# Matmuls with unread results on TensorE, from the start of a conv-attention hybrid kernel to its first exponentials

## The chip, the cores and the metric

The program runs on the 8 cores of one Trainium2 chip, four cores on each of two dies. Every core has TensorE (PE, the matrix engine), VectorE (DVE), ScalarE (ACT), GpSimd (POOL) and SyncE (SP, which issues DMAs). The time is the device time of the slowest core, in microseconds, as a median over runs. The trace shown is that of the slowest core of one profiled execution, core 7.

## What is computed

Eight images of 128 channels and 32x32 pixels go through a convolutional attention with 4 heads of 32 channels, then through a token attention with 64 heads of 2 channels, then through a mixture of 8 small networks. Only the first part is touched by the change:

```python
def _L0_conv_ref(input, bn_gamma, bn_beta, bn_mean, bn_var, dw_w, pw_w, out_w, out_b):
    scale = (bn_gamma * jax.lax.rsqrt(bn_var + EPS) * dw_w)[None, :, None, None]
    shift = (bn_beta * dw_w)[None, :, None, None]
    x = (input - mean) * scale + shift
    qkv = jnp.einsum('oc,bchw->bohw', pw_w, x)
    qkv = qkv.reshape(b, n_head, head_dim * 3, h, w)
    q, k, v = jnp.split(qkv, 3, axis=2)
    attn = jnp.einsum('bnchw,bncyx->bnhwyx', q, k) * (1.0 / np.sqrt(head_dim))
    attn = jax.nn.softmax(attn, axis=-1)          # over x, one row of 32 keys
    out = jnp.einsum('bnhwyx,bncyx->bnchw', attn, v).reshape(b, c, h, w)
    out = jnp.einsum('oc,bchw->bohw', out_w, out) + out_b[None, :, None, None]
    return out + input
...
x = _L0_conv_ref(x, ...)
t = _to_tokens(x)
t = t + _L1_attn_ref(_ln_t(t), ...)
t = t + _L1_ffn_ref(_ln_t(t), ...)
```

## The kernel before

Each engine has its own program, written out by hand, and the engines wait for each other on semaphores. An engine runs its instructions in the written order; a wait holds up everything behind it on that engine.

**The start.** SP issues the DMAs of the first image `X[:, 0]`, of the four weight tensors into `WR`, and then of the other images; ACT issues six small vectors. POOL builds `ident`, `centre_w` and `mean_w`. TensorE waits for `ident` (`const_set` 2) and for the vectors, turns the vectors (L1009), waits for the weights (`w_loaded`), turns eight weight tiles (L1013) and makes one product of two of them (L1015). ACT then copies the turned weights out in six steps (L767 to L775, `w_copied` 1 to 6). TensorE makes three bias columns (L1021) after the first of these, and the projections of image 0, `prepare(0)` to `prepare(2)`, after the sixth: q and k (L1037, two 128x512 float32 products each) and v (L1033). ACT copies q and k out (L793, L795), converts both to bf16 (L808, L810), copies v out (L786) and then one bias column (L820, which raises `w_copied` to 7).

**The raw scores.** The main loop runs over steps `t` from -8 to the end. The scores of a step are made twice: once "raw", in bf16, eight steps ahead (`raw(u, 0)` and `raw(u, 1)` with `u = t + 8`, L1059), from which a maximum per row group is taken; and then in float32 with the maximum subtracted (`scores0(t)`, L1080 and L1084), followed on ACT by the exponentials (L867). For each `u`, ACT copies the first half of the raw scores out (L841), DVE compares it with the second half (L1460) and reduces further (L1433, L1438). The results sit in a ring of three pairs of PSUM banks: the first half of `u` takes the place that the second half of `u - 2` had, so TensorE waits for DVE's L1460 of `u - 2` there, and the second half of `u` takes that of the first half of `u - 1`, which ACT's L841 frees.

In the eight steps with `t < 0` there is only the raw part. One step before the exponentials, `t = -2`, TensorE also turns the first maxima (`moves`, L1174), and at `t = START = -8` the parameters of the later network (L1157). From `t = 0` on each step has scores, raw scores, sums (L1099) and, from `t = 4`, the weighted values (L1118); the projections of the next image (L1037 again) come in at `t` = 1, 3 and 9 of each image.

**PSUM bank 7** holds the bias columns first and then, from the first L1099 on, the sums. Bank 5 is free until `prepare(2)`.

Of the kernel before, what the change touches and what calls it, by code (L numbers as in the profile page):

```python
# [14 lines left out]
P = 128  # L15
# [65 lines left out]
def spreads(t):  # L81

    g = (t - L_SPREAD) // SUB
    return g if t >= L_SPREAD and (t - L_SPREAD) % SUB == 0 and g < NSTEP else None
# [8 lines left out]
def moves(t):  # L93

    g = (t + L_MOVED) // SUB
    return g if (t + L_MOVED) % SUB == 0 and 0 <= g < NSTEP else None
# [8 lines left out]
def centres(t):  # L105

    h = t - CENTRED_FROM
    return h if 0 <= h < 2 * DRAINED else None
# [161 lines left out]
def hybrid_kernel(nc, a, out):  # L270
# [7 lines left out]
    with ExitStack() as ctx:  # L278
        def sb(name, shape, dt=F32):
            return ctx.enter_context(nc.sbuf_tensor(name, shape, dt))  # L280

        def sem(name):
            return ctx.enter_context(nc.semaphore(name))

        X = sb("X", [P, B, T])
        Yall = sb("Yall", [P, B, T])
        WT = sb("WT", [P, 9 * P])
        ident = sb("ident", [P, P])
        mean_w = sb("mean_w", [P, P])
# [48 lines left out]
        def half(ap, th):  # L338
            return ap[:, th * HALF:(th + 1) * HALF]
# [71 lines left out]
        def bank(k, n=1):  # L411
            return ps[:, k * HALF:(k + n) * HALF]
# [15 lines left out]
        def wt(what):  # L428
# [9 lines left out]
        const_set, eps_set, w_turned, w_copied, param_step, param_sd = [sem(n) for n in (  # L438
            "const_set", "eps_set", "w_turned", "w_copied", "param_step", "param_sd")]
# [48 lines left out]
        def wait(eng, s, v):  # L488
            if v > 0:
                eng.wait_ge(s, v)  # L490
# [7 lines left out]
        def pair(kind, n):  # L498

            return bank(2 * (items.index((kind, n)) % 3), 2)  # L500

        def pair_free(pe, kind, n):

            i = items.index((kind, n)) - 3
            if i < 0:
                return
            kind, n = items[i]
            if kind == "centred":
                CA.after(pe, (f"xc{n % 2}", n // 2))
            else:  # L510
                read = {"prep": b_prep_copied, "first": b_seen, "second": b_both, "scores": b_exp, "spread": b_spr}[kind]
                pe.wait_ge(read, n + 1)
# [492 lines left out]
        @block.tensor  # L1005
        def _(pe):
            pe.wait_ge(const_set, 2)
            pe.wait_ge(vectors_loaded, len(VECTORS) * INC)
            pe.transpose(bank(7)[:, 0:len(VECTORS)], PRv[0:len(VECTORS), :], ident[0:len(VECTORS), 0:len(VECTORS)])\  # L1009
                .then_inc(w_turned, 1)  # L1010
            pe.wait_ge(w_loaded, 4 * INC)
            for k in range(8):
                mm = pe.transpose(ps[:, k * P:(k + 1) * P], WR[:, k, :], ident[:, :])  # L1013
# [1 line left out]
            mm = pe.matmul(bank(6)[:, 0:P], WR[:, 3, :], centre_w[:, :], start=True, stop=True)  # L1015
            mm.then_inc(w_turned, 1)

            pe.wait_ge(bn_ready, 1)
            pe.wait_ge(w_copied, 1)
            for k in range(3):  # L1020
# [27 lines left out]
            def raw(u, half_of_keys):  # L1048

                k, duo = u // 2, u % 2  # L1050
                b, at = k // (2 * STEPS), k % (2 * STEPS) * P
                kind, made = (("first", b_first), ("second", b_second))[half_of_keys]
                pair_free(pe, kind, u)
                if at == 0 and half_of_keys == 0:
                    pe.wait_ge(b_halved, 2 * (b + 1))
                o = pair(kind, u)
                for n in range(2):
                    rows = slice(D0 * (2 * duo + n), D0 * (2 * duo + n + 1))
                    mm = pe.matmul(half(o, n), qh[b % 2][rows, at:at + P], half(kh[b % 2][rows], half_of_keys),  # L1059
                                   start=True, stop=True)  # L1060
                mm.then_inc(made, 1)

            def scores0(t):

                g, p = t // SUB, t % SUB
                b, q = g // STEPS, g % STEPS
                if p == 0:
                    pe.wait_ge(b_guard, g + 1)
                    if t == 0:
                        pe.wait_ge(const_set, CONSTANTS)  # L1070
                        pe.wait_ge(eps_set, 3 + NH0 - 1)
                pair_free(pe, "scores", 2 * t)
                pair_free(pe, "scores", 2 * t + 1)
                at = q * QS
                for s in range(2):
                    key = (2 * p + s) * P
                    for n in range(NH0):
                        rows = slice(D0 * n, D0 * (n + 1))
                        o = half(pair("scores", 2 * t + n // 2), n % 2)[:, s * QS:(s + 1) * QS]
                        pe.matmul(o, kf[b % 2][rows, key:key + P], qf[b % 2][rows, at:at + QS], start=True, stop=False)  # L1080
                    for n in range(NH0):
                        rows = slice(D0 * n, D0 * (n + 1))
                        o = half(pair("scores", 2 * t + n // 2), n % 2)[:, s * QS:(s + 1) * QS]
                        mm = pe.matmul(o, minus_same[rows], guards[b % 2][rows, at:at + QS], start=False, stop=True)  # L1084
                        if s == 1 and n % 2:
                            mm.then_inc(b_qk, 1)

            def sums0(t):

                g, p = t // SUB, t % SUB  # L1090
                if p == 0:
                    wait(pe, b_rec, g)
                if t == 0:
                    pe.wait_ge(w_copied, 7)
                pe.wait_ge(b_exp, 2 * t + 2)
                for s in range(2):
                    e = E0[:, (2 * t + s) % (2 * RING), :]
                    for n in range(NH0):
                        mm = pe.matmul(bank(7)[H * n:H * (n + 1), 0:QS], same[:, :], e[:, n * QS:(n + 1) * QS],  # L1099
                                       start=p == 0 and s == 0, stop=p == SUB - 1 and s == 1, skip_group_check=True)  # L1100
                mm.then_inc(b_sum, 1)
# [34 lines left out]
            for t in range(START, END):  # L1136
                u = t + L_RAW
                if u < NPAIR:
                    raw(u, 0)
                if spreads(t) is not None:  # L1140
                    g = spreads(t)
                    pair_free(pe, "spread", g)
                    pe.wait_ge(b_rec, g + 1)
                    o = pair("spread", g)
                    for n in (0, 2, 1, 3):

                        rows = slice(n // 2 * 2 * H, (n // 2 + 1) * 2 * H)
                        mm = pe.matmul(o[:, n * QS:(n + 1) * QS], spread[rows, n, :], rec[rows], start=True, stop=True)
                    mm.then_inc(b_spread, 1)
                if 0 <= t < NPAIR:  # L1150
                    scores0(t)
                if u < NPAIR:
                    raw(u, 1)
                if t == START:
                    pe.wait_ge(params_loaded, len(PARAMS) * INC)
                    pe.wait_ge(w_copied, 6)
                    pe.transpose(bank(6)[:, 0:NFP], PRr[0:NFP, :], ident[0:NFP, 0:NFP]).then_inc(w_turned, 1)  # L1157
                if 0 <= t - L_SUM < NPAIR:
                    sums0(t - L_SUM)
                if t in PREPARED:  # L1160
                    prepare(PREPS.index(PREPARED[t]))
                if 0 <= t - L_PV < NPAIR:
                    weighted0(t - L_PV)
                if moves(t) is not None:

                    g = moves(t)
                    pe.wait_ge(b_max, 2 * (g + 1))
                    if g == 0:
                        pe.wait_ge(param_step, PARAM_STEPS - 1)
                        pe.wait_ge(const_set, CONSTANTS)  # L1170
                    if t < L_PV:
                        wait(pe, b_guard, g)
                    for n in range(2):
                        mm = pe.matmul(bank(6)[:, QS + n * P:QS + (n + 1) * P], maxima[:, (2 * g + n) % 4, :], identb,  # L1174
                                       start=True, stop=True)
                    mm.then_inc(b_moved, 1)
                if centres(t) is not None:
                    centred(centres(t))
# [14 lines left out]
            for i, it in enumerate(ITEMS):  # L1193
# [27 lines left out]
                if image:  # L1221
                    for b in images[-1:]:
                        CA.after(pe, ("dsd", b))
                    for t in range(NT):
                        mm = pe.matmul(bank(5)[:, t * NT:(t + 1) * NT], s[:, t * P:(t + 1) * P], mean_w[:, 0:NT],
                                       start=True, stop=True)
# [3 lines left out]
                    for t in range(NT):  # L1230
                        mm = pe.matmul(bank(6, 2)[:, t * P:(t + 1) * P], x[:, t * P:(t + 1) * P], wt("v1"),
                                       start=True, stop=True)
# [91 lines left out]
            for n in range(2 * NE + LAG):  # L1324
# [12 lines left out]
                if n == GATES[0]:  # L1337

                    TD.after(pe, "ln1")
                    for b in range(B):  # L1340
                        mm = pe.matmul(bank(7)[:, 0:NE], Yt[:, b * OWN:(b + 1) * OWN], Wr[:, :], start=b == 0,
                                       stop=b == B - 1)
# [4 lines left out]
                if n == GATES[2]:  # L1347
# [3 lines left out]
                    for e in range(NE):  # L1351
                        mm = pe.matmul(bank(6, 2)[:, e * OWN:(e + 1) * OWN], sel[0:NE, e, :], wT[0:NE, :],
                                       start=True, stop=True)
                    TP.done(mm, "wb")
                    for th in range(2):
                        for b in range(B // 2):
                            mm = pe.matmul(bank(4 + th)[:, b * OWN:(b + 1) * OWN], bo[:, :], wT[0:NE, :], start=b == 0,
                                           stop=False, skip_group_check=True)
# [358 lines left out]
```

## Time and profile before

| | us |
|---|---|
| median of 3 runs (lowest, highest) | 1230.25 (1228.83, 1231.19) |
| time of the profiled execution | 1229.04 |
| span of its slowest core, 7 | 1227.2 |
| spans of the other cores | 1217.4 to 1224.3 |
| TensorE busy in that span | 1060.6 (86%) |
| VectorE busy | 856.5 (70%) |
| ScalarE busy | 835.7 (68%) |
| raw scores of image 0 begin, core 7 | 24.7 |
| first float32 scores begin, core 7 | 41.8 |
| first exponentials begin, core 7 | 44.4 |

The span runs from the first to the last instruction of the core; the profiled execution's own time is 1.8 us more. PE is the time of matmuls, PEld that of loading their stationary operand, which can lie beside a matmul. One float32 product is two records in the trace, so two 128x512 products are "x4". The granted clock is the share of TensorE's full 2.4 GHz that the chip let through: 1.00 or 0.50, which is 1.2 GHz; a value between the two is a stretch with both. The chain of waits is followed back from the last instruction; a piece on it is one whose end released the next.

### The profile page before, as it was taken

Reading aid. Unit: us, or ns where it says so; the run is one execution under the profiler, and the core shown is the slowest. Engines: PE = TensorE matmul, PEld = TensorE weight load, DVE = VectorE, ACT = ScalarE, POOL = GpSimd, SP = SyncE. Lnnn points to the kernel's source line nnn. Section 1 sums busy time; section 2 is a strip of 40 time slices with the busy share of each in tenths; the row PEclk is TensorE's granted clock in tenths of the full one; section 3 lists DMA queues with packets and bytes.
Section 4 is the critical chain, followed back from the end, with each engine's and each line's share of the span. In section 5 each row is a group of like instructions: output and inputs, shape, how many; then the busy total and the mean of one; then the engine's idle time right before and its main releaser. Section 6 shows DMA issues by size and latency. Waiting matters only on the chain.

```text
span 1227.2 us, 27975 instructions; the slowest of 8 cores (1217.4 to 1227.2 us)
## 1 busy us (share of the span) xinstructions
PE 1060.6 (86%) x11923; PEld 516.5 (42%) x11923; DVE 856.5 (70%) x1392; ACT 835.7 (68%) x889; POOL 109.9 (9%) x137
## 2 busy tenths in 40 slices
PE   6779888889798898898889899987688999999798
PEld 3345455455354454454454453454122332323343
DVE  1577788789779689688788956699844554547634
ACT  4676757666667666766766652655788998989462
POOL 2000000000000000000000000274400303031200
PEclk9699989899989898999998999978788999989999
DMA  5000000000000000000000000045641313221000
GB/s 156 2 1 2 2 2 2 1 2 2 2 1 2 1 2 2 2 2 1 2 2 2 2 2 1 1 119 196 235 114 45 86 51 87 57 70 52 15 1 18
DMA packets 39783, 41.14 MB, mean 34 GB/s; under 512 B 15254, under 2 KB 34004, under 8 KB 39660
## 3 DMA queue, kind: packets, MB, share of 16 engines
q1 hardware_dynamic: 37600, 38.44, 10.5%
q8 instruction: 95, 1.56, 0.5%
q0 software_dynamic: 2048, 0.91, 0.4%
q14 instruction: 28, 0.23, 0.1%
q10 hardware_dynamic: 12, 0.00, 0.0%
HBM read 22.02 MB, written 17.29 MB: 32 GB/s over the span
## 4 chain that ended last, share of the span: by engine, by line
PE 34%; DVE 31%; ACT 17%; issue 11%; SPq 4%; DMA 2%; POOL 0%; DVEq 0%; ACTq 0%; POOLq 0%
DVE arena L1422 13%; ACT arena L904 10%; DVE arena L1460 6%; PE ps L1080 5%; PE ps L1099 4%; DVE arena L1453 4%; PE ps L1118 3%; PE ps L1037 3%; ACT arena L841 3%; SPq L571 3%; PE ps L1033 2%; DVE arena L1433 2%; PE ps L1270 2%; PE ps L1059 2%; PE ps L1250 2%
## 5 line engine op out<-in xcount | busy, mean ns | idle before, releaser
L1422 DVE TENSOR_TENSOR arena<-arena 128x1024 f32<-128x1024 f32 x256 | 310.6, 1219 | 11.5 <-ACT arena L847 11.4
L904 ACT ACTIVATE arena<-ps 128x1536 f32<-128x1536 f32 x192 | 260.5, 1579 | 25.2 <-PE ps L1250 18.5
L867 ACT ACTIVATE arena<-ps 128x1024 f32<-128x1024 f32 x256 | 248.6, 1028 | 26.3 <-PE ps L1084 25.1
L1460 DVE TENSOR_TENSOR arena<-ps,arena 128x1024 bf16<-128x1024 f32 x128 | 156.2, 1221 | 139.2 <-PE ps L1059 135.9
L841 ACT ACTIVATE arena<-ps 128x1024 bf16<-128x1024 f32 x128 | 130.6, 1022 | 122.5 <-PE ps L1059 87.7
L1567 DVE TENSOR_TENSOR arena<-arena,mask 128x128 f32<-128x128 f32 x512 | 117.6, 292 | 128.0 <-ACT arena L904 128.0
L1099 PE MATMUL ps<-arena,same 128*32 128x256 f32 x2048 | 150.8, 416 | 52.0 <-DVE arena L1453 52.0
L1080 PE MATMUL ps<-arena 32*128 32x256 f32 x2048 | 168.7, 398 | 14.1 <-ACT arena L841 8.0
L1270 PE MATMUL ps<-arena 128*9 128x512 f32 (+7 forms) x2048 | 166.3, 423 | 6.6 <-DVE arena L1567 6.6
L1118 PE MATMUL ps<-arena 128*32 128x256 f32 x2048 | 144.4, 402 | 1.9 <-ACT Yall L852 1.1
L1059 PE MATMUL ps<-arena 32*128 32x512 bf16 x512 | 103.9, 403 | 27.3 <-ACT arena L841 20.1
L1080 PEld LDWEIGHTS ps<-arena 32*128 32x128 f32 x2048 | 96.2, 186 | 41.9 <-issue 31.6
L1250 PE MATMUL ps<-Yall,arena 51*128 51x512 bf16 (+7 forms) x768 | 92.3, 300 | 24.3 <-ACT arena L904 13.9
L1099 PEld LDWEIGHTS ps<-arena,same 128*32 128x32 f32 x2048 | 56.2, 114 | 113.7 <-DVE arena L1453 61.0
L1118 PEld LDWEIGHTS ps<-arena 128*32 128x32 f32 x2048 | 67.3, 116 | 61.2 <-issue 20.1
L1250 PEld LDWEIGHTS ps<-Yall,arena 51*128 51x128 bf16 x768 | 37.0, 96 | 124.1 <-ACT arena L904 60.1
L1084 PE MATMUL ps<-arena,minus_same 32*128 32x256 bf16 x1024 | 88.9, 270 | 0.0
L1433 DVE TENSOR_TENSOR arena<-arena 128x1024 bf16<-128x1024 bf16 (+2 forms) x192 | 87.7, 457 | 0.2
L1059 PEld LDWEIGHTS ps<-arena 32*128 32x128 bf16 x512 | 24.8, 92 | 114.5 <-ACT arena L841 56.8
L701 POOL MEMSET arena<- 128x1024 f32 x1 | 1.9, 1938 | 735.5 <-PE ps L1118 735.5
L1270 PEld LDWEIGHTS ps<-arena 128*9 128x9 f32 x2048 | 37.9, 90 | 52.4 <-DVE arena L1567 30.2
L1453 DVE RECIPROCAL arena<-ps 128x256 f32<-128x256 f32 x32 | 56.1, 1754 | 5.3 <-PE ps L1099 5.3
(210 smaller groups left out, 1063.5 us busy)
## 6 DMA issues: line engine op xcount, KB each, us to landing
arena<-kst SPq DMA_DIRECT2D x128, 96.0 KB, 2.3
kst<-arena SPq DMA_DIRECT2D x8, 768.0 KB, 3.8
X<-in_x SPq DMA_DIRECT2D x8, 512.0 KB, 10.1
kst<-arena SPq DMA_DIRECT2D x8, 512.0 KB, 4.8
attn<-arena SPq DMA_DIRECT2D x120, 18.0 KB
kst<-arena SPq DMA_DIRECT2D x8, 256.0 KB, 4.8
qst<-arena SPq DMA_DIRECT2D x12, 128.0 KB, 2.5
Yall<-qst SPq DMA_DIRECT2D x48, 24.0 KB
```

The costliest lines, as they stand in the source:

```text
L841: act.activation(seen[u // 2 % 2][:, 2 * (u % 2):2 * (u % 2) + 2, :].rearrange("p n k -> p (n k)"), pair("first", u), ACT.Copy).then_inc(b ...
L867: act.activation(slots[:, 2 * duo:2 * duo + 2], pair("scores", 2 * t + duo).rearrange("p (n s q) -> p n s q", n=2, s=2), ACT.Exp, scale=SC ...
L904: act.activation(ring[:, u % 4, c * BPC * HALF:(c + 1) * BPC * HALF], bank(BPC * (f % 2), BPC), ACT.Exp).then_inc(d_exp, 1)
L1059: mm = pe.matmul(half(o, n), qh[b % 2][rows, at:at + P], half(kh[b % 2][rows], half_of_keys), start=True, stop=True)
L1080: pe.matmul(o, kf[b % 2][rows, key:key + P], qf[b % 2][rows, at:at + QS], start=True, stop=False)
L1099: mm = pe.matmul(bank(7)[H * n:H * (n + 1), 0:QS], same[:, :], e[:, n * QS:(n + 1) * QS], start=p == 0 and s == 0, stop=p == SUB - 1 and s ...
L1118: mm = pe.matmul(bank(6)[D0 * n:D0 * (n + 1), 0:QS], V0[b % 2][:, v:v + D0], e[:, n * QS:(n + 1) * QS], start=p == 0 and s == 0, stop=p == ...
L1250: mm = pe.matmul(o, Kt[u % 4][row:row + QP, j * P:(j + 1) * P], Qt[q % 3][row:row + QP, b, :, OWN_T * j:OWN], start=True, stop=True)
L1270: mm = pe.matmul(o, V1[:, b, j, VS * (4 * s + g):VS * (4 * s + g + 1)], ring[:, (2 * p + g // 2) % 4, at:at + n], start=j == 0, stop=j == ...
L1422: dve.tensor_tensor(e, e, spread_r[g % 2], ALU.mult).then_inc(b_norm, 1)
L1460: dve.tensor_tensor(v, pair("second", u), v, ALU.max).then_inc(b_both, 1)
L1567: dve.tensor_tensor(v, v, m, ALU.min).then_inc(d_mask, 1)
```

## The change

Only TensorE's program changes. Products whose result nobody reads are put in four places: 12 of `ident` with itself before the wait for the vectors, 4 before the wait for the weights, 4 before the wait for the bias input (all into bank 5), and, in each of the eight steps with `t < 0`, three products of `mean_w` with half of image 0 (128x512, float32, into bank 7) behind the second half of the raw scores. These last wait for `w_copied` 7, since bank 7 holds the bias column until then.

```diff
             pe.wait_ge(const_set, 2)
+            for _ in range(12):
+                pe.matmul(bank(5)[:, 0:P], ident[:, :], ident[:, :], start=True, stop=True)
             pe.wait_ge(vectors_loaded, len(VECTORS) * INC)
             pe.transpose(bank(7)[:, 0:len(VECTORS)], PRv[0:len(VECTORS), :], ident[0:len(VECTORS), 0:len(VECTORS)])\
                 .then_inc(w_turned, 1)
+            for _ in range(4):
+                pe.matmul(bank(5)[:, 0:P], ident[:, :], ident[:, :], start=True, stop=True)
             pe.wait_ge(w_loaded, 4 * INC)
...
             mm.then_inc(w_turned, 1)
 
+            for _ in range(4):
+                pe.matmul(bank(5)[:, 0:P], ident[:, :], ident[:, :], start=True, stop=True)
             pe.wait_ge(bn_ready, 1)
             pe.wait_ge(w_copied, 1)
...
                 if u < NPAIR:
                     raw(u, 1)
+                if t < 0:
+                    pe.wait_ge(w_copied, 7)
+                    for _ in range(3):
+                        pe.matmul(bank(7), mean_w[:, :], half(X[:, 0, :], 0), start=True, stop=True)
                 if t == START:
                     pe.wait_ge(params_loaded, len(PARAMS) * INC)
```

TensorE's program at the start, before: the vectors (L1009), the weights (L1013, L1015), the bias columns (L1021) and the projections of q and k (L1037) and of v (L1033).

```order
L1005 UNCONDITIONAL_BRANCH
L1009 MATMUL ps<-ident,arena 128x6
L1013 MATMUL ps<-ident,arena 128x128 x8
L1015 MATMUL ps<-centre_w,arena 128x128
L1021 MATMUL ps<-CV,arena 128x1 x3
L1037 MATMUL ps<-X,WT 128x512 x4
L1033 MATMUL ps<-WT,X 128x128 x8
```

The same place in the changed kernel, whose lines are numbered four to six higher; the new rows are those that read `ident` alone.

```order
L1005 UNCONDITIONAL_BRANCH
L1009 MATMUL ps<-ident 128x128 x12
L1011 MATMUL ps<-ident,arena 128x6
L1014 MATMUL ps<-ident 128x128 x4
L1017 MATMUL ps<-ident,arena 128x128 x8
L1019 MATMUL ps<-centre_w,arena 128x128
L1023 MATMUL ps<-ident 128x128 x4
L1027 MATMUL ps<-CV,arena 128x1 x3
L1043 MATMUL ps<-X,WT 128x512 x4
L1039 MATMUL ps<-WT,X 128x128 x8
```

Nothing has changed places; each new group stands ahead of a wait, and what waits there is behind it.

TensorE's program in the eight steps ahead of the exponentials, before: the last products of the start, the raw scores (L1059), the turned parameters (L1157), the turned maxima (L1174) and the first float32 scores (L1080).

```order
L1046 MATMUL ps<-PT,centre_w 128x1
L1059 MATMUL ps<-arena 128x512 x4
L1157 MATMUL ps<-ident,arena 128x80
L1059 MATMUL ps<-arena 128x512 x24
L1174 MATMUL ps<-arena 128x128 x2
L1059 MATMUL ps<-arena 128x512 x6
L1080 MATMUL ps<-arena 128x256 x4
```

The same in the changed kernel, where L1065 are the raw scores, L1163 the new products, L1184 the turned maxima and L1086 the float32 scores; the end of the stretch is shown.

```order
L1065 MATMUL ps<-arena 128x512 x4
L1163 MATMUL ps<-X,mean_w 128x512 x3
L1184 MATMUL ps<-arena 128x128 x2
L1065 MATMUL ps<-arena 128x512 x4
L1163 MATMUL ps<-X,mean_w 128x512 x3
L1065 MATMUL ps<-arena 128x512 x2
L1086 MATMUL ps<-arena 128x256 x4
```

The raw scores of one step and of the next, which stood in one row, now have three new 128x512 products between them, eight times in all, and the first float32 scores stand behind the last of these.

## Rows read from the trace of the kernel before

**Rows 1.** Chain of waits, the start: start us, length us, what.

```profile
2.73 6.59 DMA arena<-in_L_attn_w_proj
9.37 1.97 PE ps L1013 x8
...
12.44 1.41 PE ps L1021 x6
13.86 6.50 PE ps L1037 x8
20.39 1.11 ACT arena L795
...
25.30 0.06 ACT CV L820
```

**Rows 2.** Raw-score stretch: length, busy PE, PEld, DVE, ACT, POOL (records), granted clock, DMA.

```profile
24.70:42.00 17.30, 9.42 (x42) 1.83 (x43) 14.18 (x24) 10.40 (x15) 0.00 (x0) 0.55 0.00 0
```

**Rows 3.** Chain of waits, the first float32 scores, sums and projections.

```profile
40.46 1.23 DVE arena L1460
...
41.83 1.23 PE ps L1080 x8
...
44.38 0.05 ACT arena L867
...
46.35 1.24 PE ps L1080 x8
...
48.87 0.43 PE ps L1059 x2
...
50.76 1.93 PE ps L1037 x4
...
57.81 0.61 PE ps L1080 x8
...
59.08 0.24 PE ps L1059 x2
59.32 1.00 PE ps L1099 x16
60.32 1.93 PE ps L1037 x4
```

**Rows 4.** Stretches of 2 us, columns as in rows 2.

```profile
14.00:16.00 2.00, 2.00 (x3) 0.97 (x4) 0.11 (x2) 0.00 (x0) 0.00 (x0) 1.00 0.97 330
...
26.00:28.00 2.00, 0.95 (x4) 0.23 (x6) 1.59 (x4) 1.19 (x2) 0.00 (x0) 0.58 0.00 0
...
48.00:50.00 2.00, 2.00 (x22) 0.72 (x18) 0.66 (x1) 1.10 (x2) 0.00 (x0) 0.50 0.00 0
50.00:52.00 2.00, 2.00 (x15) 0.87 (x8) 1.30 (x3) 0.84 (x1) 0.00 (x0) 0.94 0.00 0
```

**Rows 5.** TensorE in order of time, later in the run: 128x512 and 128x128 float32.

```profile
772.33 1.02 PE L1133 MATMUL ps<-Yall,WT 128*128 128x512 f32 x2
773.18 1.02 PE L1134 MATMUL ps<-X,centre_w 128*128 128x512 f32 x2
...
807.62 3.78 PE L1231 MATMUL ps<-WT,X 128*128 128x128 f32 x16 [1.44 <-DVE arena L1514]
...
815.88 2.03 PE L1231 MATMUL ps<-WT,X 128*128 128x128 f32 x16
```

**Rows 6.** All engines in order of time, the first 40 us.

```profile
1.24 0.29 POOL L661 TENSOR_SCALAR_AFFINE_SELECT ident<-ident 128x128 f32<-128x128 f32 x1 [0.23 <-POOL ident L660]
...
7.47 0.24 PE L1009 MATMUL ps<-ident,arena 6*128 6x6 f32 x1 [7.47 <-DMA arena<-in_L_conv_out_b]
...
37.50 0.39 PE L1174 MATMUL ps<-arena 128*128 128x128 bf16 x2 [0.89 <-DVE arena L1438]
```

**Rows 7.** Spans and mean granted clock of the shortest and the longest core.

```profile
core 0: 1217.4 us, clock 0.937
...
core 7: 1227.2 us, clock 0.930
```

**Rows 8.** Core 7, a stretch of 100 us, columns as in rows 2.

```profile
700.00:800.00 100.00, 90.30 (x754) 41.95 (x746) 68.07 (x71) 49.86 (x75) 13.01 (x9) 1.00 0.00 1
```

## The prediction

> **What bounds the kernel now.** I read the chain of waits first, for the start and the first exponentials, then the granted clock in short stretches, then TensorE in order of time for the price of each new product. The change touches only the first 42 us of TensorE's program, so all that matters is which engine is late there.
>
> The start is one chain: the last weights land at 9.3, then TensorE's L1013 and L1015 (9.37 to 11.80), ACT, L1021, the projections L1037 (6.50 us for 8 records), and from 20.39 ACT alone up to L820, which ends at 25.36 and raises `w_copied` to 7 [rows 1]. In the raw stretch, 24.7 to 42, DVE is busy 14.18 us of 17.30 and TensorE 9.42 [rows 2]; its last link is DVE's L1460, which ends at 41.69 and lets TensorE start the first float32 scores at 41.83 [rows 3]. That is 1.8 us of DVE work per step, with ACT in its gaps; TensorE waits. From 41.83 on TensorE is the chain: scores, then the exponential L867 at 44.38, the next scores at 46.35, sums, and L1037 at 50.76 [rows 3].
>
> The clock needs care. The granted column says 1.00 in 14:16, falls in 26:28 (mean 0.58) after a stretch of short raw products with waits, is 0.50 in 48:50 and rises in 50:52 (0.94) while TensorE is busy without a gap [rows 4]. So half rate (1.2 GHz) ran from about 26.3 to 50.2, 23.9 us. But in 14:16 the pace contradicts the column: L1037's 8 records take 6.50 us, 0.81 each [rows 1], while 4 records of the same form take 1.93 at 60.32, 0.48 each [rows 3], and by the starts of two later groups, 772.33 and 773.18, a 128x512 float32 product (two records) takes 0.85 [rows 5]. So TensorE ran at half rate in L1037, and the column shows 1.00 only because no change of rate had been recorded yet. The change wants both slow stretches at full rate, 2.4 GHz.
>
> **The start, part by part.** `ident` is ready at 1.53 [rows 6]. A 128x128 float32 record costs 3.78/16 = 0.236 us in one group and 2.03/16 = 0.127 in a later one [rows 5]; these are half and full rate. The first 12 products are 24 records: 3.0 to 5.7 us, done by 7.2, ahead of L1009 at 7.47 [rows 6]: free, in the wait for the vectors. The next 4, 8 records from about 7.7, take 1.0 to 1.9 us and end between 8.7 and 9.6; L1013 started at 9.37, so at most 0.2 late. The last 4 start at about 11.3 behind L1015 and end at 12.3 to 13.3; L1021 started at 12.44, so 0 to 0.9 late. In return, at full rate: L1037 takes 8 x 0.43 + 0.2 = 3.6 instead of 6.5, that is -2.9; L1013 and L1015, 10 records and 2.43 us, could give 0.9 more, and L1021 some of its 1.41. I take L1037 at full rate throughout and 0.2 for what comes before it, net of the delay: **-3.1**. Ends: -0.6 if the clock rises only halfway through L1037 and L1021 is 0.9 late; -3.9 if all of it is at full rate. From L1037's end to `w_copied` 7 there are 4.97 us of ACT's chain (20.39 to 25.36), unchanged, so this term goes through. `w_copied` 7 then comes at about 22.3.
>
> **The raw steps.** Three 128x512 products are 3 x 0.85 = 2.55 us at full rate, and TensorE runs them in order between the raw scores of one step and the next. Around them stand the raw scores, 0.24 for each half (59.08 to 59.32) [rows 3], and the drain of a float32 product before the next bf16 ones, 0.2 (1.93 minus 4 x 0.43). A step is then 2.55 + 0.7 = 3.25 us, above DVE's 1.8, so the three products do not fit in TensorE's waits: **TensorE becomes the bound of the eight steps**, and DVE and ACT wait for it. From `w_copied` 7 to the first float32 scores: 8 x 2.55 = 20.4, seven times 0.7 = 4.9, and 1.4 once each for the last drain, the turned parameters, L1174 (0.39 [rows 6]) and the ninth first half. That is 26.7; before it was 41.83 - 25.36 = 16.5. **+10.2**. The last L1460 is then hidden behind the eighth group. Ends: raw scores at 0.42 a step and nothing for the drain, 24.0, is +7.5; 1.0 a step, 28.6, is +12.1. I stay with 0.7, since each of its parts has its own row.
>
> The new wait for `w_copied` 7 holds the parameters' turn L1157 and all raw scores behind it, but ACT's L841 of the first step comes after L820 in ACT's program anyway. L1157 comes 2.6 us later relative to the raw scores; DVE reads it between two L1460 and has over 1 us to spare in each step.
>
> **The first float32 steps.** At full rate from the first of them: 41.83 to 44.38 (2.55) and 46.35 to 48.87 (2.52) become 1.27 each, as 57.81 to 59.08 shows; 48.87 to 50.76 (1.89) becomes 1.24, as 59.08 to 60.32 shows [rows 3]. 1.28 + 1.25 + 0.65 = **-3.2**. Ends: -2.5 if the sums were hidden; -4.2, half of the 8.4 us, if TensorE bound all of it.
>
> **The sum.** -3.1 + 10.2 - 3.2 = **+3.9 us**. The profiled execution, 1229.04, would become 1232.9; the median of the runs lies 1.2 above it, 1230.25, and becomes **1234.2**. Nothing behind the first exponentials makes up for it: the chain goes on through TensorE, ACT and DVE of each step. The ends of the three terms together give -0.6 to +9.0.
>
> **The rivals.**
>
> *The start stays at half rate.* At full rate the first 12 products end at about 4.5, and TensorE then waits 3 us for the vectors; the clock also fell before, in 26:28, after a stretch with waits [rows 4]. If it falls again there and rises only in the raw steps, the start costs +0.9 instead of -3.1 and the sum is +7.9: 1238.2. For it: the waits for the DMAs stay. Against: the next products follow at 7.7, and L1013 to L1037 then stand nearly without a gap. Chance 0.10.
>
> *No difference.* Not slower where I forecast slower: with every record of the start at full rate (-3.9) and 0.42 for the raw scores of a step (+7.5), the sum is +0.4: 1230.7. It needs the weight loads and the drains to lie wholly beside matmuls; it decides below about 3.05 us a step. For it: loads of weights often do overlap. Against: the bf16 products use 32 rows that the running float32 product uses too, and 60.32 shows the drain. Chance 0.22.
>
> *Faster.* The price of the clock by the cores: core 0 had a mean of 0.937 and 1217.4 us, core 7 0.930 and 1227.2 [rows 7]. 0.007 x 1227 / 0.5 is 17 us less at half rate for 9.8 us, 0.57 us each. 23.9 us of half rate would then be worth 13.6, and the sum would be -3.1 + 10.2 - 13.6 = -6.5: 1223.7. It decides above 0.40 us each. Against: in the raw steps TensorE's rate is not on the chain [rows 2], so only the float32 steps can gain; the cores also differ in when their weights land. Chance 0.07.
>
> *All eight cores dense at once.* If the dense new products brought the granted clock below 1.00 on all cores, by 13/16, the 20.4 us would become 25.1 and the sum +8.6: 1238.9. In 700:800 core 7 is 90% busy at 1.00 [rows 8], so I give it 0.04. The Trainium skill, "TensorE: Matmul & The Clock Gate", Part 1 (The HAM clock gate), has such a rule: a peak-current limit takes a die to 13/16 of the clock when three or more of its cores run dense matmuls. The trace of before does not agree, at 1.00 with all cores at work.
>
> **How the numbers follow.** The forecast of +2.5 to +7, at 1234.2, has 0.57. Slower by over 0.2% (2.5 us, about what a measurement of this kernel can tell from no change) is 0.57 + 0.10 + 0.04 = 0.71; within 0.2% is 0.22; faster is 0.07. The range runs from 1230.0, which takes in the no-difference case, to 1239.0, which takes in both slower rivals: left out are faster and the last tenth above.
>
> **What the profile after would show.** L1037 of image 0 (L1043 there) with 8 records in about 3.6 us, starting near 13.7: the start term. The raw scores one step apart by 3.25 us, TensorE without a wait between them, DVE and ACT waiting for TensorE: the middle term. The first float32 scores near 49 instead of 41.8 and the first exponential 1.3 us behind them, at a granted clock of 1.00: the last term. The projections that started at 50.76 would start near 54.7. The prediction fails if the new products take less than 2.5 us a step, if DVE still ends the raw steps, or if the clock is at 0.50 in them.

## The result, and the profile after

The changed kernel is slower: 1241.91 us against 1229.73 by the medians, a ratio of 1.0102 with a 95% interval of [1.008, 1.0123]. The forecast was +3.9 us, to 1234.2; the range ended at 1239.0. One of the seven runs of the changed kernel, 1304.90 us with the four cores of one die at a mean clock near 0.79, is left out of the ratio, as such slow runs occur with the kernel before as well. The profiled execution took 1241.91 us. Its cores are the first thing to look at:

```profile
core 0: 1229.9 us, clock 0.939
core 1: 1225.0 us, clock 0.943
core 2: 1240.0 us, clock 0.918
core 3: 1235.7 us, clock 0.924
core 4: 1233.9 us, clock 0.939
core 5: 1226.4 us, clock 0.944
core 6: 1231.6 us, clock 0.939
core 7: 1228.9 us, clock 0.939
```

Before, the spans lay between 1217.4 and 1227.2 and the mean clocks between 0.930 and 0.937. Now six cores have a *higher* mean clock than any of before, and two neighbours, 2 and 3, a lower one; these two are the longest. In the other runs of the comparison the means show the same with other pairs, cores 0 and 1 at 0.922 and 0.916 in one of 1245.97 us, 2 and 3 at 0.921 and 0.925 in one of 1239.58 us; when the clock was low in them only a trace could tell.

Two chains of waits therefore have to be read: of core 7, whose clock kept up, and of core 2. First core 7 (start us, length us, what; L1043 are the projections, L1065 the raw scores, L1163 the new products, L1086 the float32 scores, L867 the exponentials):

```profile
11.75 3.71 PE ps L1043 x8
...
20.41 0.07 ACT CV L820
...
23.43 0.54 PE ps L1065 x4
23.97 2.77 PE ps L1163 x6
26.74 0.54 PE ps L1065 x4
...
47.03 0.43 PE ps L1086 x8
...
48.17 0.05 ACT arena L867
...
52.73 1.93 PE ps L1043 x4
```

This answers to [rows 1, 3]. The projections of the start take 3.71 instead of 6.50. A raw step is 2.77 + 0.54 = 3.31 us of nothing but TensorE, where before its last link was DVE's L1460. The first exponential follows the first float32 scores after 1.14 instead of 2.55, and the next projections start 5.70 after these scores instead of 8.93.

The same for core 2:

```profile
9.38 1.09 PE ps L1017 x8
...
12.80 3.70 PE ps L1043 x8
...
25.11 0.63 PE ps L1065 x4
25.74 3.37 PE ps L1163 x6
29.11 0.63 PE ps L1065 x4
...
53.61 0.52 PE ps L1086 x8
...
61.30 2.33 PE ps L1043 x4
```

The order is the same, but from the raw steps on the same matmuls take longer, 3.37 for 2.77 and 2.33 for 1.93, a factor of 1.21 to 1.22. A raw step is 4.00 us. The stretches of core 2 show why (length, busy PE, PEld, DVE, ACT, POOL, granted clock, DMA share and GB/s):

```profile
16.00:18.00 2.00, 2.00 (x10) 1.88 (x9) 0.00 (x0) 1.46 (x2) 0.00 (x0) 1.00 0.99 338
18.00:20.00 2.00, 2.00 (x10) 2.00 (x10) 0.00 (x0) 2.00 (x2) 0.00 (x0) 0.83 0.54 154
...
28.00:44.00 16.00, 16.00 (x42) 5.37 (x41) 7.64 (x13) 5.53 (x7) 0.00 (x0) 0.81 0.00 0
...
100.00:170.00 70.00, 64.06 (x766) 34.91 (x758) 53.01 (x62) 45.44 (x50) 0.00 (x0) 0.81 0.01 1
...
176.00:178.00 2.00, 2.00 (x22) 1.31 (x24) 1.74 (x3) 1.51 (x2) 0.00 (x0) 0.88 0.00 0
178.00:180.00 2.00, 2.00 (x42) 1.16 (x38) 0.98 (x1) 1.68 (x3) 0.00 (x0) 1.00 0.05 12
```

The granted clock falls at about 18 us to 0.81, *before the first raw-step product*, while TensorE runs the v projections at full rate and the images are still being loaded, and it stays near there until about 177 us, long after the last new product. A value between 0.50 and 1.00 is therefore not always a stretch with both: the 0.81 of 28:44 is steady, and the matmuls in it are longer by nearly as much. Core 7 in the same stretches:

```profile
18.00:20.00 2.00, 1.75 (x11) 1.57 (x12) 0.16 (x1) 2.00 (x2) 0.08 (x1) 1.00 0.48 149
...
28.00:44.00 16.00, 16.00 (x52) 5.70 (x51) 9.46 (x15) 6.05 (x9) 0.00 (x0) 1.00 0.00 0
...
100.00:170.00 70.00, 60.39 (x834) 31.70 (x830) 57.89 (x69) 48.15 (x55) 0.00 (x0) 0.95 0.01 2
```

The weighted values of the whole attention (L1124; minimum, median and maximum in ns, then first and last start) tell what that costs, first on core 2, then on core 7:

```profile
L1124 PE MATMUL ps<-arena x2048: 379/379/634, 93.5 to 770.8; 128*32 128x256 f32 x187
```

```profile
L1124 PE MATMUL ps<-arena x2048: 379/379/634, 80.5 to 759.2; 128*32 128x256 f32 x187
```

Core 2 is 6.6 us behind core 7 at the first float32 scores (1.0 of it because its first weight product, L1017, started later, at 9.38 against 8.40), 11.6 behind at the end of this stage, and 11.1 at the end of the program. All of its extra time comes from the first part.

Two more cores lost time in another way. On core 4 the clock fell to half rate behind the start, and the first group of products took 5.42 us instead of 2.84:

```profile
22.00:24.00 2.00, 2.00 (x3) 0.72 (x3) 1.23 (x1) 0.26 (x1) 0.48 (x1) 0.50 0.03 8
```

From L820 to the first float32 scores core 4 needed 29.4 us and core 6, also at 0.50 in 22:24, 27.8; cores 0, 1, 5 and 7 needed 26.3 to 26.4.

### The profile page after: what moved, and what is told of

Read it like the earlier page. It is cut to its first block, busy times and chain, and to the rows that moved or that the text cites. A ratio compares the mean times of both kernels' runs of the same rounds, so it can differ in the third digit from the quotient of the medians.

```text
span 1240.0 us, 28150 instructions; the slowest of 8 cores (1225.0 to 1240.0 us)
## 1 busy us (share of the span) xinstructions
PE 1095.3 (88%) x12011; PEld 535.2 (43%) x12011; DVE 857.3 (69%) x1392; ACT 836.2 (67%) x889; POOL 109.9 (9%) x137
## 4 chain that ended last, share of the span: by engine, by line
PE 38%; DVE 28%; ACT 17%; issue 10%; SPq 4%; DMA 2%; POOL 0%; DVEq 0%; ACTq 0%; POOLq 0%
DVE arena L1432 13%; ACT arena L904 12%; PE ps L1086 5%; DVE arena L1470 5%; PE ps L1105 5%; DVE arena L1463 4%; PE ps L1124 4%; PE ps L1043 3%; ACT arena L841 3%; PE ps L1039 3%; PE ps L1065 3%; SPq L571 2%; PE ps L1163 2%; PE ps L1280 2%; DVE arena L1443 2%
## 5 line engine op out<-in xcount | busy, mean ns | idle before, releaser
L1432 DVE TENSOR_TENSOR arena<-arena 128x1024 f32<-128x1024 f32 x256 | 310.1, 1217 | 11.5 <-ACT arena L847 11.4
L867 ACT ACTIVATE arena<-ps 128x1024 f32<-128x1024 f32 x256 | 248.6, 1028 | 27.6 <-PE ps L1090 26.5
L1086 PE MATMUL ps<-arena 32*128 32x256 f32 x2048 | 174.0, 407 | 11.8 <-ACT arena L841 7.6
L1124 PE MATMUL ps<-arena 128*32 128x256 f32 x2048 | 145.4, 405 | 1.9 <-ACT Yall L852 1.1
L1065 PE MATMUL ps<-arena 32*128 32x512 bf16 x512 | 103.3, 403 | 19.3 <-ACT arena L841 16.5
L1086 PEld LDWEIGHTS ps<-arena 32*128 32x128 f32 x2048 | 99.6, 191 | 38.2 <-issue 28.8
L1124 PEld LDWEIGHTS ps<-arena 128*32 128x32 f32 x2048 | 67.7, 116 | 62.4 <-issue 19.0
L1090 PE MATMUL ps<-arena,minus_same 32*128 32x256 bf16 x1024 | 91.8, 275 | 0.0
L1065 PEld LDWEIGHTS ps<-arena 32*128 32x128 bf16 x512 | 24.5, 92 | 107.1 <-ACT arena L841 51.3
```

The lines of the kernel that those rows point to most:

```text
L867: act.activation(slots[:, 2 * duo:2 * duo + 2], pair("scores", 2 * t + duo).rearrange("p (n s q) -> p n s q", n=2, s=2), ACT.Exp, scale=SC ...
L1124: mm = pe.matmul(bank(6)[D0 * n:D0 * (n + 1), 0:QS], V0[b % 2][:, v:v + D0], e[:, n * QS:(n + 1) * QS], start=p == 0 and s == 0, stop=p == ...
L1432: dve.tensor_tensor(e, e, spread_r[g % 2], ALU.mult).then_inc(b_norm, 1)
```

## The experiments

Each is a whole kernel, made from the changed one by the edit shown, or from before where it says so. Before was run beside each of them on the same chip, and the ratios are to those runs. There were three chips: the first four experiments below ran on one, the late loads of the images on the two others. "The start's products" are the 20 of `ident`.

**Which half of the change brings the 0.81?** The start's products alone:

```diff
-                if t < 0:
-                    pe.wait_ge(w_copied, 7)
-                    for _ in range(3):
-                        pe.matmul(bank(7), mean_w[:, :], half(X[:, 0, :], 0), start=True, stop=True)
```

> The 20 products of the start stay, the three per raw step are left out. Two theories of where the extra 8 us over the forecast come from. Theory START: the full-rate start itself brings the granted clock of two neighbouring cores down to 0.81 (it fell at 18 to 19 us in the changed kernel, before any raw product ran), and it stays there to about 170 us. Then a pair of cores shows 0.81 here too, and the kernel is at about 1230 to 1235, with the undisturbed cores some 3 us shorter than before. Theory RAW: the dense raw products bring it down. Then no core shows 0.81, and the time is 3 us below before: about 1227, faster by 0.25%.

Measured: 0.9988 [0.9964, 1.0011], no difference, 1229.84 in the profiled execution. Cores 4 and 5 fell, core 4 in these stretches:

```profile
16.00:18.00 2.00, 2.00 (x10) 2.00 (x9) 0.00 (x0) 2.00 (x3) 0.00 (x0) 0.81 0.99 348
...
100.00:170.00 70.00, 64.06 (x812) 33.83 (x806) 56.79 (x67) 48.01 (x54) 0.00 (x0) 0.81 0.01 2
```

So the raw products are not needed for it; RAW falls, START stands. The gain of the start is there and lost again on such a pair: core 4 has its first float32 scores at 36.7 instead of 40.4, and its last weighted values at 755.4 as before. The ratio by itself says little, since 12 of the 22 runs of before in it also have a pair of cores at a mean of 0.922 or less; where in the run these fell, no trace shows.

The raw-step products alone:

```diff
-            for _ in range(12):
-                pe.matmul(bank(5)[:, 0:P], ident[:, :], ident[:, :], start=True, stop=True)
...
-            for _ in range(4):
-                pe.matmul(bank(5)[:, 0:P], ident[:, :], ident[:, :], start=True, stop=True)
...
-            for _ in range(4):
-                pe.matmul(bank(5)[:, 0:P], ident[:, :], ident[:, :], start=True, stop=True)
```

> The three products per raw step stay, the 20 of the start are left out. Theory START: no core at 0.81, the start as long as before, the raw steps 3.3 us each at full rate (the first one or two at half rate, 5.1 us of products), so about +10 + 2 - 3 = +9 us on every core: 1238. Theory RAW: a pair of cores at 0.81 from the raw steps on, to about 170 us: about 1247, and those two cores 10 us longer than the others.

Measured: 1.0068 [1.0036, 1.01], 1240.0 in the profiled execution, whose eight cores lie closer together (1225.7 to 1238.2) and never show 0.81 before 170 us. Core 2 in the raw steps, without an idle moment:

```profile
28.00:44.00 16.00, 16.00 (x48) 5.65 (x49) 9.51 (x14) 6.41 (x8) 0.00 (x0) 1.00 0.00 1
```

START's figure was 1238. The raw products cost their time in TensorE's order and do not bring the 0.81, even on all eight cores at once.

**Does it matter what the raw products stream, or how many there are?** The constant tile in place of the image:

```diff
-                        pe.matmul(bank(7), mean_w[:, :], half(X[:, 0, :], 0), start=True, stop=True)
+                        pe.matmul(bank(7), mean_w[:, :], spread[:, :, :].rearrange("p n a -> p (n a)"), start=True, stop=True)
```

> The change, but the three products per raw step stream the constant tile spread (ones and zeros, nearly all zero, the same 128x512 float32 shape) instead of the image, after a wait for the constants. The time of the products and their order are the same; only the numbers that pass through the array differ. Theory START (fell at 18 to 19 us): 0.81 on a pair of cores as in the change, about 1242. Theory RAW, with the fall due to what the products stream: no 0.81, about +4 on every core, 1234.

Measured: 1.01 [1.0067, 1.0134], as the change. Cores 0, 1, 4 and 5 of the profiled execution fell to 0.81 before the raw steps; core 0:

```profile
18.00:20.00 2.00, 2.00 (x11) 2.00 (x10) 0.00 (x0) 2.00 (x2) 0.00 (x0) 0.81 0.68 149
```

One product per raw step instead of three (`range(3)` becomes `range(1)`):

> One product per raw step instead of three, with the start as in the change. A raw step is then 3.3 - 1.7 = 1.6 us of TensorE, less than DVE's 1.8, so the order of the raw steps costs nothing: undisturbed cores at -3 (start) and -3 (first float32 steps at full rate) if the clock stays up, that is about 1224. Theory START: a pair of cores at 0.81 all the same, and the slowest core at 1230 to 1235. Theory RAW: no 0.81 with a third of the products, 1224.

Measured: 1.0011 [0.9976, 1.0046]. Cores 2 to 7 of the profiled execution were at 0.81 in 18:20. Core 0 was not, and had its last weighted values at 748.9, against 754.3 on core 0 of before: the 5 us were there to be had.

**What in the start brings it?** The fall came while the DMAs moved over 300 GB/s. The loads of images 1 to 7 moved behind the third projection, in the changed kernel:

```diff
-            for b in range(1, B):
-                sp.dma_start(X[:, b, :], x_v[:, b, :]).then_inc(x_loaded[b], INC)
...
             sp.dma_start(mask[:, :], a["mask"]).then_inc(mask_loaded, INC)
+            sp.wait_ge(b_prep, 3)
+            for b in range(1, B):
+                sp.dma_start(X[:, b, :], x_v[:, b, :]).then_inc(x_loaded[b], INC)
```

> The change, with the loads of images 1 to 7 issued only after the third projection of image 0, so that no image is being loaded while the start's projections run. Theory LOADS: the fall of the clock to 0.81 on pairs of cores (at 15.5 to 18.5 us, while TensorE runs the projections at full rate and the DMAs still move some 300 GB/s) needs both at once; then no core falls, and all are near +4: 1234. Theory START (projections at full rate right from the start are enough): pairs of cores fall to 0.81 as in the change: 1242.

Measured: 1.0049 [1.0019, 1.0078], between the two figures. In the profiled execution, 1239.2, no core fell to 0.81 in the first 170 us. Core 2, its longest but one, in the projections, in the loads, and much later:

```profile
16.00:18.00 2.00, 2.00 (x10) 2.00 (x10) 0.00 (x0) 2.00 (x2) 0.00 (x0) 1.00 0.00 0
...
22.00:28.00 6.00, 6.00 (x19) 2.06 (x18) 2.50 (x6) 1.02 (x1) 0.00 (x0) 0.90 1.05 344
```

```profile
900.00:950.00 50.00, 49.73 (x524) 15.09 (x524) 22.77 (x93) 46.47 (x34) 0.00 (x0) 0.81 0.33 87
```

The 0.90 is a stretch that begins at half rate, not one at 0.81. The early fall is absent, as LOADS said, though on another chip than the experiments so far; but here cores 2 and 3 fell in the token attention. A pair did so at 900 to 950 us in four other profiles too (one product per step, the constant tile, and below the random weights and one product with late loads), so neither the start's products nor the order of the loads decides that. Some runs of before have a pair at a mean of 0.913 to 0.918 and 5 to 10 us longer (9 of 29 beside this experiment a pair at 0.922 or less); when, no trace shows. The 1234 expected would be the other six cores' alone: 1224.1 to 1232.5. Why the late falls come is open.

The same edit on the kernel before:

> The kernel before with nothing but the late loads of images 1 to 7: what the order of the loads is worth by itself. All theories: no difference (within 1 us), since no image but the first is needed before 50 us and no core of before fell to 0.81 in its first 170 us.

Measured: 1.0002 [0.9989, 1.0015]. The order of the loads by itself changes the time by nothing that can be told. It does change the start: with the images behind them the last weights landed 4.3 to 4.8 us after their issue on the eight cores, before 4.9 to 6.6, so the expectation's reason, that no image but the first is needed early, was not the whole of it.

The start's products and the late loads, no raw products:

> The start's 20 products and the late loads of images 1 to 7, no product in the raw steps. Theory LOADS: no core at 0.81 in the first 170 us, the start 3 us shorter on every core, all behind it as before: about 3 us below before, 1227. Theory START: pairs of cores at 0.81, the gain lost on them, 1230 or more, as with the early loads.

Measured: 0.9979 [0.9966, 0.9993], 1226.64 in the profiled execution, in which no core showed 0.81 in the first 170 us. Against the late loads alone (1.0002, on the same chip and to the same runs of before), this is the gain of the start, kept. From the 0.9988 of the early loads, on another chip, the times do not tell it apart, since the intervals overlap; the profiles do, with two cores at 0.81 there and none here. An earlier start of the projections does not explain that: they began at 10.7 to 11.6 here, and at 11.3 and 11.4 on the two cores that fell there.

**Is it random operands beside loads, wherever they meet?** The raw products alone with a random weight, `wt("q0")` for `mean_w`, first with the loads as they were, then with the late loads:

> Only the raw-step products, three per step, without those of the start, but with a projection weight (numbers drawn at random) as the stationary operand instead of mean_w, whose elements are all 1/128. The time and order of the products are the same. Theory DATA: the projections fell because both operands are random, and the raw products with mean_w did not because one is constant; then pairs of cores fall to 0.81 in the raw steps and the time is about 1247 to 1250. Theory LOADS, or any that needs the start itself: no 0.81, as with mean_w, about 1239.

> No products in the start; three per raw step with a random projection weight as the stationary operand; images 1 to 7 loaded after the third projection, so that the loads (some 300 GB/s from 22 to 35 us) run beside random products at full rate. Theory BOTH (random operands at full rate together with the loads bring the fall, wherever they meet): pairs of cores at 0.81 from about 30 us on, the time at 1245 or more. Theory START (it is particular to the first 20 us): no 0.81 in the first 170 us, about 1237, as with the early loads.

Measured: 1.0046 [1.0025, 1.0067] and 1.0053 [1.0038, 1.0069], no core at 0.81 in the first 170 us in either profile (in the first, cores 2 and 3 were at 0.81 from 900 to 950 us). With the late loads, core 0 ran random products at full rate beside them:

```profile
24.00:26.00 2.00, 2.00 (x6) 0.80 (x5) 1.23 (x1) 0.23 (x1) 0.00 (x0) 1.00 0.96 381
...
28.00:30.00 2.00, 2.00 (x8) 0.49 (x6) 1.71 (x2) 0.05 (x1) 0.00 (x0) 1.00 0.99 315
```

DATA and BOTH fall: dense products and loads a few us later don't do it. What else about the start takes part wasn't isolated.

**A version that keeps the gains.** One raw product per step, without the start's products, and then with them and the late loads:

> No products in the start, one product per raw step instead of three. Theory START: no core at 0.81. The start is as before (raw scores from about 23), the raw steps as long as before within 1 us (17.1 to 17.8), and the first float32 steps gain up to 3.2 us if the clock is at full rate by then, which one product a step may or may not hold: 1228 to 1231 against 1230 of before on a quiet chip, 0 to 3 us shorter than before's runs of the same call.

> The start's products, one product per raw step, and the loads of images 1 to 7 after the third projection. Theory LOADS: no core at 0.81, start -3, raw steps +0.7, float32 steps up to -3: about 5 us below before's runs of the same call. Theory START: pairs of cores at 0.81 to about 170 us, as with one product per step and early loads: no difference to before.

Measured: 1.0005 [0.9983, 1.0028] and 0.9987 [0.996, 1.0014], neither a difference. In the second profile six of the eight cores fell to half rate between 19 and 22 us, and none to a steady 0.81 in the first 170 us. One product per step brought full rate back by 32 us but did not hold it: the first exponentials came 2.5 or 2.6 us after the first float32 scores on six cores, as before, and not 1.4; in the first profile on one core. So: late loads, the start's products, and two products in each of the last four raw steps, where full rate is needed next:

```diff
-                if t < 0:
+                if -4 <= t < 0:
                     pe.wait_ge(w_copied, 7)
-                    for _ in range(3):
+                    for _ in range(2):
```

> The start's 20 products, the loads of images 1 to 7 after the third projection, and two products in each of the last four raw steps only (three in all eight in the change). Theory LOADS: no core at 0.81 in the first 170 us. The start gives -3; a raw step with two products is 1.7 + 0.7 = 2.4 us of TensorE against 2.07 us as it was, four times 0.3, so +1.3; the first float32 steps at full rate give up to -3.2. About 4 to 5 us below before's undisturbed runs: 1225. If the clock is not up by the first float32 scores, 1227 to 1229. Theory START, with the loads of no account: 0.81 on a pair of cores, and no gain.

Measured: **0.9965 [0.9948, 0.9983]**, faster than before by 0.35%, with 1224.77 in the profiled execution and no core at 0.81 in its first 170 us. Core 7's float32 steps as one stretch, and its chain of waits (L1164 the products, L1087 the scores, L1044 the projections):

```profile
38.60:44.60 6.00, 4.57 (x71) 2.57 (x71) 3.43 (x5) 5.10 (x6) 0.00 (x0) 1.00 0.00 0
```

```profile
27.02 3.71 PE ps L1164 x4
30.73 0.54 PE ps L1066 x4
31.27 1.91 PE ps L1164 x4
...
38.61 0.71 PE ps L1087 x8
...
44.57 1.93 PE ps L1044 x4
```

The first group of products still runs at half rate, 3.71 us; from the second on a step is 1.91 + 0.54 = 2.45 us, and the float32 steps run at 1.00. The projections of the second image start at 44.57; before it was 50.76 with a first weight product 1.3 us later, and 52.73 on core 7 of the changed kernel. This chip is also one on which none of the 20 runs of before compared had a pair at 0.922 or less; what the version does where pairs fall more often was not measured.

## Why the prediction was wrong

**The three terms of the sum held on core 7.** In the changed kernel its last weights landed 5.1 us after their issue at 2.73, at 7.83; before at 9.32 [rows 1]. TensorE was then still at the four products ahead of them:

```profile
arena<-in_L_attn_w_proj SPq DMA_DIRECT2D x1, 64.0 KB, 5.1
```

```profile
7.40 1.16 PE L1014 MATMUL ps<-ident 128*128 128x128 f32 x8
...
8.40 1.04 PE L1017 MATMUL ps<-ident,arena 128*128 128x128 f32 x8
```

So the delay was 0.6 where I took at most 0.2, as I had fixed the landing where one trace had it. From the landing to `w_copied` 7 core 7 needed 20.48 - 7.83 = 12.65 us, before 25.36 - 9.32 = 16.04: -3.4 where I took -3.1, since the weights' own products ran at full rate too. From there to the float32 scores: 47.03 - 20.48 = 26.55, forecast 26.7, so +10.1 for +10.2. From these to the projections: 5.70 for 8.93, -3.2 as forecast. The sum is +3.5 for +3.9. On cores 4 and 6 the middle term was 3.0 and 1.4 us longer, by the half rate behind the start that the prediction looked for only ahead of the projections. "TensorE becomes the bound of the eight steps" is what the chain shows. The rivals of a start at half rate, of no difference and of the clock's price by the cores did not come.

**What failed is the step that held the granted clock at 1.00 when it was not 0.50.** I took the stretch 700:800, 90% busy at 1.00 [rows 8], to stand for every dense stretch, and gave a lower clock with all cores dense a chance of 0.04. In the profiled execution it came on cores 2 and 3, and each of the other runs compared has at least one pair at a mean of 0.928 or less beside cores at 0.94. The time is that of the slowest core: the span of core 7 was 1.7 us longer than before (1228.9 for 1227.2, with weights 1.5 earlier), core 2 was 11.1 behind it, and together that is +12.8, against +12.2 by the medians. The rival had the right level, 0.81, and two details wrong. Its place: the fall does not come from the raw products (alone they never showed it in the first 170 us, with constant or random weights), but from the start, which the sum entered as a pure gain; with the start's products alone it came too, on the same chip on which the raw products alone did not bring it. And its price: I charged it to the raw steps only, 4.7 us; it held for about 160 us and cost some 5 us there and as much again in the float32 steps behind.

**The 13/16.** The Trainium skill, "TensorE: Matmul & The Clock Gate", Part 1 (The HAM clock gate), tells of a peak-current limit that takes a whole die to 13/16 once three of its cores run dense matmuls. The level agrees, 0.81. The rest does not: here it took pairs of neighbouring cores (2 and 3; 4 and 5; 0, 1, 4 and 5; 2 to 7), with cores 0 and 1 at 1.00 in 28:44 while 2 and 3 of the same die were at 0.81, and the eight cores of the raw products alone stayed at 0.97 to 1.00 in 28:44, without an idle moment on core 2. I had set the rule aside because one trace did not show it; that trace had no start at full rate.

**What is shown of the cause, and what is not.** Four profiles have the start at full rate with the loads beside it (the change, the start's products alone, one product per step, the constant tile), and each has the early fall; four have the loads beside a start at half rate (before, and the three kernels with raw products alone and early loads), and none has it. On one chip both kinds were run, so the full-rate start is shown to bring it, on two to six of the eight cores. That the loads are needed is argued only: the four profiles with a full-rate start and late loads have no early fall, but they come from two other chips, on which a full-rate start with early loads was not run, and the chips differ in how often runs of before have a pair at 0.922 or less (12 of 22, 9 of 29, 0 of 20). That current is the cause was not shown either.

## What to carry to other kernels

Work done only to keep a clock up has a price in the engine's order: three products a step cost 10 us here, two still made a step 2.45 us for 2.07, and one fitted in the waits but did not hold full rate on every core. So put it only just ahead of the stretch that needs full rate. Before running eight cores at full rate through a stretch that was slow, look for what else runs there, such as loads, and read the granted clock of every core afterwards, since the slowest one sets the time. A trace in which a limit did not show says little about a stretch that ran at half rate in it.

## What the runs showed of the hardware

A granted clock of a steady 0.81, between the two levels, on pairs of neighbouring cores: from about 18 us to 177 us on core 2, with the same matmuls 1.21 times as long (2.33 for 1.93). It began in the start and ended between 174 and 178 us in the profiles of four different kernels, whatever ran in between, raw products or none, while TensorE was nearly as busy behind it (61.38 us of 70 in 180:250 on core 2, at 0.95) as in it (64.06 of 70 in 100:170).

A granted clock of 1.00 in the first 20 us can't be taken as read: the column says it in 14:16 both before, where the projections took 6.50 us, and after, where they took 3.71. The lengths of matmuls with a known form tell it.

The order of the loads moves the weights: with seven images of 512 KB queued behind them in the start, the last 64 KB of weights landed 4.9 to 6.6 us after their issue, and 4.3 to 4.8 us with those loads issued later, each on the eight cores of one profile of the kernel before.
